# Attention ordered by head group and query tile, the first query tile's units of four groups ahead

### Which function is being tuned?

```python
xn = _layernorm(x)                                  # second block
q, k, v = (proj(w) for w in (wq, wk, wv))           # 32 heads of 16
q, k = _apply_rope(q, sin, cos), _apply_rope(k, sin, cos)
scores = jnp.einsum('bnth,bnsh->bnts', q, k) * (1.0 / math.sqrt(h))
attn = softmax(where(causal, scores, -inf))
out = einsum('bnts,bnsh->bnth', attn, v).transpose(0, 2, 1, 3).reshape(B, T, C)
x = x + out @ wo.T + _L1_ffn_ref(xn, A, B, Wr)      # four LoRA experts, top 2
```

### What was edited?

A unit is now one head group and one query tile. A unit of the first tile has two events "X", one of the second tile four; each event holds two key blocks of four heads and 128 queries, where before it held one key block of four heads and up to 256 queries. The first tile's units of groups 0 to 3 come first, then the second tile's units of the same groups, then groups 4 to 7 with both tiles in turn. Each unit has its own row shifts, output transpose and division. The keys of the second half and the second query tile are needed only by units of the second tile. The reload of a pair waits for the last "X" of the group's second tile.

```diff
-PIECES = [(h, qt, kh) for qt, kh in ((0, 0), (1, 0), (1, 1)) for h in range(HG)]
-SECOND = 2 * HG
+UNITS = [(u, i) for i in range(2) for u in range(NSTK)] + [(u, i) for u in range(NSTK, GROUPS) for i in range(2)]
+UNIT_AT = {unit: n for n, unit in enumerate(UNITS)}
+def pieces(i):
+    return [(h, kh) for kh in range(i + 1) for h in range(HG)]
+def block_pairs(i):
+    return 2 * (i + 1)
...
-    return kb // (T // 2) * P + (0 if kb in OWN else others_before(kb) * P // (SHARE - 1) // 2 * 2)
+    return 0 if kb in OWN else others_before(kb) * P // (SHARE - 1) // 2 * 2
+def pair_from(i, p):
+    return first_query(2 * p) if p // 2 == i else 0
 def masked_to(kb):
-    return kb // (T // 2) * P + (P if kb in OWN else min(P, ((others_before(kb) + 1) * P + 1) // (SHARE - 1) + 1))
+    return P if kb in OWN else min(P, ((others_before(kb) + 1) * P + 1) // (SHARE - 1) + 1)
...
+def score_queue():
+    first = [("S", u, 0, n) for u in range(NSTK) for n in range(HG)]
+    first += [("S", u, 1, n) for u in range(2) for n in range(HG)]
+    first += [("S", u, 1, n) for u in range(2) for n in range(HG, 2 * HG)]
+    queue = first + [("S", u, i, n) for u, i in UNITS[NSTK + 2:] for n in range(len(pieces(i)))]
+    for u, i in UNITS:
+        at = queue.index(("S", u, i, len(pieces(i)) - 1)) + 1
+        queue.insert(min(at + (2 if UNIT_AT[u, i] > 1 else 4), len(queue)), ("SHIFT", u, i))
+    return queue
 def attention_plan():
-    ahead = [("S", u, n) for qt in range(NQT) for u in range(NSTK) for n in range(qt * HG, (qt + 1) * HG)][:EARLY]
-    queue = [("S", u, n) for u in range(GROUPS) for n in range(len(PIECES)) if ("S", u, n) not in ahead]
-    for u in range(GROUPS):
-        at = queue.index(("S", u, len(PIECES) - 1)) + 1
-        queue.insert(min(at + (2 if u else 0), len(queue)), ("SHIFT", u))
-    start, queue = queue[:START], queue[START:]
-    plan, given, rate = ahead + start, 0, len(queue) / ((GROUPS - 1) * T - T // 2)
+    queue = score_queue()
+    blocks = [(u, i, p) for u, i in UNITS for p in range(block_pairs(i))]
+    last_of = {(u, i): n for n, (u, i, p) in enumerate(blocks)}
+    def earliest(e):
+        if e[1] >= NSTK:
+            return last_of[e[1] - NSTK, 1] + 3
+        return LATE_AT if e[0] == "S" and e[2] == 1 and e[3] >= HG else 0
+    plan, queue = queue[:EARLY + START], queue[EARLY + START:]
     project = [("PROJ", i, n) for i in range(NQT) for n in range(1 + 3 * DONE_C)]
-    for x in range(GROUPS * T):
-        u, kb = divmod(x, T)
-        plan.append(("X", u, kb))
+    given, rate, out = 0, len(queue) / (PROJECT_AT[0] - 1), []
+    for x, e in enumerate(blocks):
+        assert ("SHIFT", *e[:2]) in plan, e
+        plan.append(("X", *e))
         if x > PROJECT_AT[-1]:
-            more = min(len(project), -(-len(project) // (GROUPS * T - x)))
+            more = min(len(project), -(-len(project) // (len(blocks) - x)))
             plan, project = plan + project[:more], project[more:]
-        if x % 2 and x >= LAG:
-            plan += [("PV", *divmod(x - n, T)) for n in (LAG, LAG - 1)]
-        if kb == LAG and u:
-            plan.append(("OUT", u - 1))
-        while given < min(len(queue), rate * (x + 1)) and x >= (queue[given][1] - NSTK + 1) * T + 2:
+        if out:
+            plan.append(out.pop())
+        if x >= LAG:
+            done = blocks[x - LAG]
+            plan.append(("PV", *done))
+            if last_of[done[:2]] == x - LAG:
+                out.append(("OUT", *done[:2]))
+        while given < min(len(queue), rate * (x + 1)) and x >= earliest(queue[given]):
             plan.append(queue[given])
             given += 1
         for i in range(NQT):
             if x == PROJECT_AT[i]:
-                assert given == len(queue)
+                assert given == len(queue), (given, len(queue))
                 plan.append(("TURN", i))
             elif x == PROJECT_AT[i] + 1:
                 plan.append(("LESS", i))
-    return plan + [("PV", GROUPS - 1, kb) for kb in range(T - LAG + 1, T)] + [("OUT", GROUPS - 1)]
-LAG = 3
-PROJECT_AT = ((GROUPS - 2) * T + 5, (GROUPS - 2) * T + 9)
+    for done in blocks[-LAG:]:
+        plan.append(("PV", *done))
+    return plan + out + [("OUT", *UNITS[-1])]
+LAG = 2
+LATE_AT = 6
+PROJECT_AT = (42, 44)
 DONE_C = CH - 1
-EARLY, START = NSTK * HG + 2 * HG, 10
+EARLY, START = 14, 6
 PLAN = attention_plan()
 S_EVENTS = [e for e in PLAN if e[0] in ("S", "SHIFT", "OUT", "TURN")]
 S_AT = {e: n for n, e in enumerate(S_EVENTS)}
 X_AT = {e: n for n, e in enumerate(e for e in PLAN if e[0] == "X")}
 S_RING, X_RING, P_RING = 3, 2, 4
 TAIL = S_AT[("TURN", 0)]
+def last_block(u, i):
+    return X_AT[("X", u, i, block_pairs(i) - 1)] + 1
...
             def load_again(u):
-                sp.wait_ge(S["x_full"], X_AT[("X", u - NSTK, T - 1)] + 1)
+                sp.wait_ge(S["x_full"], last_block(u - NSTK, 1))
                 load_queries(u, 0, QS, first_in[u % NSTK])
                 load_keys(u, 0, SEQ, first_in[u % NSTK])
...
             for n in range(len(JOBS)):
+                if n == len(JOBS) - 1:
+                    shift_rows(*UNITS[0])
                 write_parts(n)
                 if n == JOBS.index((T // 2 - 1, "k")):
                     written(n - 1, n)
@@ -405,21 +445,23 @@
                     written(JOBS.index((OWN[1], "q")))
                     for u in range(SECOND_EARLY):
                         load_queries(u, P, QS, tile1_in[u])
+            shift_rows(*UNITS[1])
             written(*range(len(JOBS) - 3, len(JOBS)))
             for u in range(SECOND_EARLY):
                 load_keys(u, HALF, SEQ, second_in[u])
+                shift_rows(*UNITS[2 + u])
             for u in range(SECOND_EARLY, NSTK):
                 load_queries(u, P, QS, tile1_in[u])
             for e in PLAN:
-                if e[0] == "SHIFT":
-                    shift_rows(e[1])
+                if e[0] == "SHIFT" and UNIT_AT[e[1:]] >= NSTK:
+                    shift_rows(*e[1:])
                     u = SECOND_EARLY + e[1]
                     if u < NSTK:
                         load_keys(u, HALF, SEQ, second_in[u])
-                    if e[1] == 1:
+                    if e[1:] == (1, 1):
                         sp.wait_ge(S["v_full"], T)
                         sp.dma_start(wo_raw[:, :, :], wo_d.rearrange(rows, p=P)).then_inc(S["wo_in"], 16)
-                elif e[0] == "X" and e[2] == T - 1 and e[1] + NSTK < GROUPS:
+                elif e[0] == "X" and e[2:] == (1, block_pairs(1) - 1) and e[1] + NSTK < GROUPS:
                     load_again(e[1] + NSTK)
...
-            def scores(u, kb):
-                n = X_AT[("X", u, kb)]
-                slot = u % NSTK
-                if kb == 0:
-                    pe.wait_ge(shift_in[slot], (u // NSTK + 1) * 32)
-                    if u < NSTK:
-                        pe.wait_ge(S["pads_r"], u + 1)
+            def scores(u, i, p):
+                n = X_AT[("X", u, i, p)]
+                slot, unit = u % NSTK, UNIT_AT[u, i]
+                if p == 0:
+                    pe.wait_ge(shift_in[unit % NSTK], (unit // NSTK + 1) * 32)
+                    if unit < NSTK:
+                        pe.wait_ge(S["pads_r"], unit + 1)
                 after(pe, S["x_read"], n - X_RING + 1)
-                q0, q1 = first_query(kb), masked_to(kb)
+                q0 = pair_from(i, p)
                 view = x_view(n)
-                stairs = kb not in OWN
-                k0 = (kb % (T // 2)) * P
                 for b in range(2):
-                    for j in range(2):
-                        last = te.matmul(view[:, b, j * 256 + q0:(j + 1) * 256], k_stk[slot][0:KR + 2, 2 * b + j, kb * P:(kb + 1) * P],
-                                         q_stk[slot][0:KR + 2, 2 * b + j, q0:QS], start=(j == 0), stop=(j == 1 and not stairs),
-                                         skip_group_check=True)
+                    kb = 2 * p + b
+                    stairs = kb // (T // 2) == i and kb not in OWN
+                    for j in range(HG):
+                        last = te.matmul(view[:, b, j * P + q0:(j + 1) * P], k_stk[slot][0:KR + 2, j, kb * P:(kb + 1) * P],
+                                         q_stk[slot][0:KR + 2, j, i * P + q0:(i + 1) * P], start=(j == 0),
+                                         stop=(j == HG - 1 and not stairs), skip_group_check=True)
                     if stairs:
-                        at = kb // (T // 2) * P
-                        last = te.matmul(view[:, b].rearrange("p (j q) -> p j q", j=2)[:, :, q0:q1], stair[:, k0:k0 + P],
-                                         identb[:, q0 - at:q1 - at].unsqueeze(1).broadcast_to([P, 2, q1 - q0]),
+                        q1, k0 = masked_to(kb), (kb % (T // 2)) * P
+                        last = te.matmul(view[:, b].rearrange("p (j q) -> p j q", j=HG)[:, :, q0:q1], stair[:, k0:k0 + P],
+                                         identb[:, q0:q1].unsqueeze(1).broadcast_to([P, HG, q1 - q0]),
```

(191 more changed lines are left out.)

8 lines of the change are left out of this document (3 added, 5 removed).

### What does the profiler show before the change?

How to read it: one execution, slowest core, us unless ns; L and a number is a source line. 1 busy time by engine, 2 the same in 40 slices (tenths; PEclk the granted TensorE clock), 3 DMA queues, 4 the chain that set the end, 5 groups by cost and what they waited for, 6 DMA issues and landing times.

```text
span 276.5 us, 4756 instructions; the slowest of 8 cores (266.8 to 276.5 us)
## 1 busy us (share of the span) xinstructions
PE 231.4 (84%) x1629; PEld 155.5 (56%) x1629; DVE 200.3 (72%) x492; ACT 128.7 (47%) x239; POOL 113.6 (41%) x102
## 2 busy tenths in 40 slices
PE   0628888679999999999886996489789799999984
PEld 0326655468777877788564751035445456666552
DVE  2647888997699898969899289676747688883201
ACT  3476475621646454541524531025647357675421
POOL 4426594954757689988313500000107201011100
PEclk9986999959999999999999899558979799999995
DMA  6997056500022202022267045625907526000002
GB/s 152 292 265 222 0 168 143 150 0 1 2 57 58 57 2 57 0 60 71 53 114 161 0 97 130 117 59 136 217 4 145 101 62 130 0 3 3 0 2 76
DMA packets 32357, 23.29 MB, mean 84 GB/s; under 512 B 23245, under 2 KB 26829, under 8 KB 31950
## 3 DMA queue, kind: packets, MB, share of 16 engines
q1 hardware_dynamic: 32334, 23.00, 35.0%
HBM read 18.50 MB, written 4.46 MB: 83 GB/s over the span
## 4 chain that ended last, share of the span: by engine, by line
PE 61%; DVE 14%; DMA 11%; SPq 5%; issue 4%; ACT 3%; POOL 1%; DVEq 0%; ACTq 0%; POOLq 0%
PE ps L556 25%; PE ps L766 7%; PE ps L718 6%; PE ps L746 6%; DMA k_stk<-kparts 6%; PE ps L562 4%; DMA biases<-in_biases 3%; PE ps L568 2%; PE ps L663 2%; PE ps L806 2%; DVE ps L1141 2%; SPq L369 1%; DVE ps L1159 1%; PE ps L693 1%; PE ps L752 1%
## 5 line engine op out<-in xcount | busy, mean ns | idle before, releaser
L1063 ACT ACTIVATE probs<-ps 128x1024 f32<-128x1024 f32 (+3 forms) x64 | 43.7, 709 | 52.6 <-PE ps L746 33.9
L1376 DVE CUSTOM_DVE_ANT_0 masked<-ps,stair 128x512 bf16<-128x512 f32 x64 | 41.6, 687 | 16.7 <-PE ps L718 16.5
L534 POOL TENSOR_SCALAR_AFFINE_SELECT probs<-probs 128x512 f32<-128x512 f32 x16 | 10.2, 635 | 91.3 <-ACT probs L1063 91.3
L718 PE MATMUL ps<-k_stk,q_stk 96*128 96x512 bf16 x96 | 38.4, 432 | 9.0 <-DMA k_stk<-kparts 6.4
L480 POOL TENSOR_TENSOR prod_qk<-qkv 128x1024 f32<-128x1024 f32 x16 | 37.9, 2382 | 9.4 <-DVE qkv L1112 5.9
L491 POOL TENSOR_TENSOR prod_av<-pe,qkv 128x1024 f32<-128x1024 f32 x15 | 35.6, 2388 | 9.5 <-ACT pe L955 9.5
L746 PE MATMUL ps<-q_stk,k_stk 98*128 98x256 bf16 (+5 forms) x256 | 32.8, 245 | 0.8 <-DMA q_stk<-shift_t 0.8
L746 PEld LDWEIGHTS ps<-q_stk,k_stk 98*128 98x128 bf16 x256 | 21.2, 103 | 12.0 <-issue 3.1
L766 PE MATMUL ps<-probs,vpad 128*32 128x256 f32 (+5 forms) x512 | 25.0, 316 | 0.0
L930 ACT CAST part<-ps 128x512 bf16<-128x512 f32 x30 | 17.5, 584 | 15.7 <-PE ps L562 8.6
L451 POOL TENSOR_TENSOR rstd<-vare,neg_half 128x1 f32<-128x1 f32 x16 | 8.8, 549 | 35.6 <-DVE vare L1105 32.6
(11 more groups left out here) (169 smaller groups left out, 511.3 us busy)
## 6 DMA issues: line engine op xcount, KB each, us to landing
kparts<-part SPq DMA_DIRECT2D x16, 192.0 KB, 3.3
xs<-in_x SPq DMA_DIRECT2D x8, 256.0 KB, 6.5
k_stk<-kparts SPq DMA_DIRECT2D x8, 192.0 KB, 3.9
k_stk<-kparts SPq DMA_DIRECT2D x12, 128.0 KB, 4.3
k_stk<-kparts SPq DMA_DIRECT2D x4, 384.0 KB, 5.4
raws<-in_wq SPq DMA_DIRECT2D x4, 256.0 KB, 5.4
raws<-in_wff SPq DMA_DIRECT2D x4, 256.0 KB, 8.0
raws<-in_wk SPq DMA_DIRECT2D x1, 1024.0 KB, 9.8
```

Source lines behind the costliest of these rows:

```text
L718: te.matmul(bank, q_stk[u % NSTK][0:KR, h, qt * P:(qt + 1) * P], k_stk[u % NSTK][0:KR, h, kh * HALF:(kh + 1) * HALF], start=True, stop=Tru ...
L1063: sc.activation(probs[:, n % P_RING, :, q0:QS], src, ACT.Exp, scale=SM_SCALE).then_inc(S["x_read"], 1)
L1376: v.tensor_tensor_reduce(masked[:, k % 2, :], src, stair[:, :], 1.0, -3.0e38, ALU.add, ALU.max, col).then_inc(S["s_read"], 1)
```

### How fast was the old version?

| | before |
|---|---|
| time, median of 3 | 277.67 us |
| profiled execution, its own time | 278.26 us |
| its slowest core (core 3), span | 276.5 us |
| spans of the cores | 266.8 to 276.5 us |
| TensorE busy | 231.4 us (84%) |
| VectorE busy | 200.3 us (72%) |
| ScalarE busy | 128.7 us (47%) |
| exponentials, 64 | 43.7 us |
| masked row maxima, 64 | 41.6 us |
| scores for the exponentials, 256 matmuls | 32.8 us |
| multiplication by the values, 512 instructions | 25.0 us |
| stairs of the mask, 96 matmuls | 18.3 us |

### Faster or slower?

Change in run time: +4.3%.

The kernel became slower: 290.31 us median (288.25 to 292.16, 4 runs) beside 278.12 us before, a ratio of 1.0433 with a 95% interval of 1.0321 to 1.0544.

What follows compares the result with a forecast made beforehand. The prediction took a hole before the first exponentials, then TensorE, as the bound. Its terms, 14 + 4 - 3.4 - 1 - 3 - 4 + 2 = 8.6 us, 8 kept, gave 269.7 us, range 263 to 276 us.

Steps and rivals of the forecast that it cites:

- The step that failed: Before the first exponentials: first-tile units run in the hole, so first scores come at about 169 us, 14 us earlier.
- The 2 us counted for it: At the reloads of stacked keys: TensorE probably stops once, not twice, entered in the sum as 2 us gained.
- The clock term: Between 180 and 190 us: with TensorE busy the granted clock should not drop, worth up to 4 us.
- The cost terms: TensorE's added work: narrower value products 3.4 us, wider score pairs about 1 us, twice the shifts and output transposes about 3 us.
- The 3 us for twice the shifts and output transposes: On TensorE, per unit: shifts and output transposes double in number, costing about 3 us.
- The 1 us for the wider pairs of scores: On TensorE, scores for the exponentials: the wider pairs add about 1 us.
- its 4 us for the moved row maxima: Among the exponentials: about 16 row maxima formerly done ahead now fall there, costing 4 us of TensorE.
- some 7 us of added small operations: On VectorE: some 32 more small operations of about 0.22 us each, 7 us, fit into its idle time.
- The forecast's own way to the other side: VectorE and three shared banks set the list's pace, TensorE waits at every event: 281 us; chance of slower 0.08.

Runs made afterwards that it cites:

- both cuts: Kernel with the three waits removed, value products over 80 of 128 queries and row maxima over 256 of 512 keys: 278.6 us median, beside 278.9 us before.

### Why was the prediction wrong?

The forecast was 269.7 us. In the kernel before, TensorE waits from about 170 to 183 us, before the first exponentials; this is the hole. The units (one head group and one query tile each) of the first tile would fill it and start 14 us earlier, the clock would be kept up (4 us), one of two stops for a reload would go (2 us), 16 row maxima moved behind the start would cost 4 us, and the narrower units about 7.4 us of TensorE: 8.6 us in sum, of which it kept 8. The kernel took 290.3 us beside 278.1.

In what follows TensorE's time is split into idle time, loss to the lower granted clock, and work, which is busy time at the full clock; all are means of eight cores from 145 us on.

- **Main cause.** The units make TensorE do more, and nothing was saved that could pay for it, since the new order put new waits in place of the old one. TensorE's work is 106.6 us instead of 98.7: by this account 7.9 of the 11.7 us by which the mean span grew, and idle time and slow clock make up the other 3.8 us. Two runs bear it out. With all units kept but run group by group as before, the kernel still took 287.1 us, a ratio of 1.026 (1.016 to 1.036) beside 1.043 for the change, with the same added work (8.0 us) and no more idle time. With the new waits reduced and units and order kept, it took 283.6 us, a ratio of 1.019 (1.012 to 1.027). The first of these has a stop of its own, of 2.1 to 3.4 us, the second still one of 3.0 to 5.3 us. So of the 4.3% by which the kernel got slower, the units account for some 2%, and the waits that the order brought for about as much.
- **The step that failed: an earlier start was counted as time saved.** The first exponentials did begin 10.7 us earlier in the mean (171.3 instead of 182.0 us). But the hole, the stretch from the 17th to the 33rd row maximum, held only 5.3 us of idle TensorE time and 3.9 us of slow clock, beside the 14 and 4 us that were counted: the forecast counted the whole stretch as gain, though TensorE's 12 matmuls of 170 to 180 us kept it busy for 5.30 of the 10 us on the slowest core. And the hole was empty only on TensorE. VectorE was busy 11.1 of its 13.6 us with the row maxima on which every later unit waits, and the page of before showed it: 7.79 of 10 us from 170 to 180 us. With 7.9 us of TensorE work put between the score pieces, the same 16 maxima took 19.0 us. The first unit of the second tile started only at 190.5 us on the slowest core, behind its own maxima and shift.
- **Idle time moved, it did not go.** It fell by 2.4 us in the hole and rose by 2.0 us in the projections, where score pieces set among them stopped TensorE behind VectorE's rotation, and by 1.7 us around the reload. The reload does stop TensorE once instead of twice, as forecast, but for 4.6 us on the slowest core, where the two stops before took 2.5 and 1.7 us: its transfer took 10.15 us after the last issue, where the longer of the two before took 6.58. The 2 us counted for it did not come. In all, idle rose from 19.1 to 21.8 us. With the early pieces put back, the second tile's pieces two events sooner and the pieces of a reloaded group later, the kernel took the 283.6 us above: these waits, with the slow clock near them, are worth about 2.4% of the time before.
- **The clock term failed too.** From 180 to 190 us, where the 4 us were counted, the granted clock was 0.90 instead of 0.56 on the slowest cores. But it was 0.59 from 190 to 200 us, after the wait for the second tile's shift, and 0.60 from 210 to 220 us, around the end of the reload. In all the loss to the slow clock rose by 1.1 us.
- **The cost terms held as a sum, in part by luck.** Value products of four heads take 2.72 us per group before (1.00, 0.79, 0.57, 0.36) and 3.14 after (0.57 four times, 0.43 twice), 3.4 us over eight groups; their work rose by 3.1 us. The 3 us for twice the shifts and output transposes were too much: the transposes of the shifts rose by 1.4 us, and the output transposes, 16 before and after, fell by 0.5. The 1 us for the wider pairs of scores was too little: these rose by 1.2 us and the stairs of the mask by 0.9. The score pieces, the same in number, rose by 0.9. The forecast's sum was 7.4 us, the account says 7.9. What its 4 us for the moved row maxima came to, no run separates.
- **VectorE was not simply out of the way.** The forecast let some 7 us of added small operations fit into its idle time; VectorE's busy time rose by 5.8 us. Between the 25th and the 41st exponential of the kernel with the waits reduced, a steady stretch of 27.5 us, TensorE has 26.3 us of work. Less TensorE work (1.6 us) made it 1.4 us shorter, less VectorE work alone also 1.4 us, and with both cuts 1.9 us less TensorE work was worth 1.8 us. In the whole of that kernel TensorE's work counts for less: 7.7 us taken from the value products gave back about 2.4 us by the ratios, with overlapping intervals, and 22.5 us taken from VectorE about 4.6 us.

The forecast's own way to the other side, VectorE as the pace and the hole only spread out, with the added matmuls in full, gave 281 us. It was near to what came, but had no new waits in it.

The Trainium skill (Perfetto Trace Analysis, "Optimization Strategy") says that where the most-contended engine changes over a kernel, interleaving the regimes may help. Here no run shows that it did: the units in the old order took 287.1 us, in the new order 290.3, and in the new order with its waits reduced 283.6, where the interval overlaps that of the old order. In none of them did it pay for the units.

What stays open: how much of the last 5.8 us of the kernel with reduced waits (283.6 beside 277.7) is TensorE's work and how much VectorE's. In the steady stretch both count; around the reload TensorE work taken away only turned into waiting and slow clock; a share for each is not shown. A kernel that starts the first tile early with the old, wider matmuls was not tried.

### What carries over to other kernels?

Before a hole on one engine is filled, look at who is busy in it: if another engine runs a chain there that everything later needs, the filling work has to leave that chain's pace alone, or the hole only moves. And add up the idle time in the hole, since it bounds what filling can save. Splitting units to make them startable earlier adds their fixed costs to the whole kernel, so these are to be set against the idle time that really goes, and not against the earlier start. When a wait is taken away in a list that all engines follow in order, look for the next transfer queued behind the same loads.

### What was not expected of the hardware?

A shift transfer of two rows of 1 KB took 1.60 to 2.80 us in the chains of the changed kernel, and 5.97 to 8.40 us on the eight cores of the kernel in which it was issued right behind a reload of nearly 1 MB and the 1 MB of output weights: moving a small transfer's issue behind large ones moved its landing as well. Halving the elements of a row maximum from 512 to 256 took it from 687 to 422 ns, not to half. And 7.7 us taken from the value products gave back about 2.4 us of the whole kernel by the ratios, with overlapping intervals; in the profiled executions idle time is 1.7 us and the loss to the lower clock 2.4 us higher with this cut. Part of that need not come from the cut: the kernel before, too, had a lower mean granted clock beside this run than beside the one that it is compared with (0.926 and 0.935).
